# ctx ahead of x, and the transform matrices ahead of the other constants, in the loads of batch 0

**Trace summary.** The page is one execution under the profiler, slowest core; times in us unless marked ns, Lnnn a source line. Parts: engine busy times, 40 slices in busy tenths (PEclk is TensorE's granted clock), DMA queues, the critical chain, the costliest instruction groups (busy, mean ns, idle before and its releaser), DMA issues.

```text
span 1302.8 us, 23564 instructions
## 1 busy us (share of the span) xinstructions
PE 1226.1 (94%) x7408; PEld 1101.9 (85%) x7408; DVE 958.7 (74%) x2272; ACT 731.2 (56%) x1452; POOL 598.6 (46%) x584
## 2 busy tenths in 40 slices
PE   3589999999999998869999999999999999999996
PEld 2468888888888887758999999999999999999986
DVE  2788888888888887478577668767866876786664
ACT  5755656666556552366565556556555655565551
POOL 2565555555555653244345345434533553454321
PEclk8799999999999999989999999999999999999999
DMA  7323333333332230342011101110100111011000
GB/s 247 115 73 90 90 101 94 108 108 121 89 89 89 89 89 33 130 130 80 21 47 50 49 32 64 48 48 32 64 32 32 64 48 48 32 64 33 33 17 33
DMA packets 42971, 93.10 MB, mean 71 GB/s; under 512 B 4784, under 2 KB 22320, under 8 KB 42928
## 3 DMA queue, kind: packets, MB, share of 16 engines
q1 hardware_dynamic: 42928, 92.57, 22.5%
HBM read 63.13 MB, written 16.78 MB: 61 GB/s over the span
## 4 chain that ended last, share of the span: by engine, by line
PE 42%; DVE 10%; issue 4%; ACT 2%; DVEq 0%; POOL 0%; ACTq 0%; POOLq 0%
PE ps_t L1597 6%; PE ps_f L102 5%; PE ps_f L103 5%; PE ps_f L104 5%; PE ps_o L102 4%; PE ps_o L103 3%; PE ps_o L104 3%; DVE neg_row_max L1415 3%; PE ps_s L102 3%; PE ps_s L104 3%; PE ps_s L103 3%; DVE bn L1380 1%; DVE probs_t_lo L1429 1%; DVE x L1441 1%; DVE y_t_lo L1446 1%
## 5 line engine op out<-in xcount | busy, mean ns | idle before, releaser
L1194 POOL TENSOR_SCALAR probs<-probs,row_inv,tanh_gates 128x1024 f32<-128x1024 f32 x128 | 153.7, 1201 | 226.9 <-DVE row_inv L1422 226.9
L1278 ACT ACTIVATE probs_t_hi<-ps_t 128x512 fp32r<-128x512 f32 x256 | 138.6, 594 | 119.2 <-PE ps_t L1597 119.2
L1415 DVE TENSOR_REDUCE neg_row_max<-ps_s 128x1 f32<-128x1024 f32 x128 | 155.6, 1215 | 59.1 <-PE ps_s L104 58.8
L1269 ACT ACTIVATE probs<-ps_s,neg_row_max 128x1024 f32<-128x1024 f32 x128 | 143.4, 1120 | 64.8 <-DVE neg_row_max L1415 64.8
L1429 DVE TENSOR_TENSOR probs_t_lo<-ps_t,probs_t_hi 128x512 fp32r<-128x512 f32 x256 | 163.9, 682 | 9.7 <-ACT probs_t_hi L1278 9.5
L102 PE MATMUL ps_o<-probs_t_hi,v_t_lo 128*128 128x256 f32 x512 | 152.8, 298 | 4.5 <-DVE x L1441 4.5
L1597 PEld LDWEIGHTS ps_t<-ident,probs 128*128 128x128 f32 x1024 | 117.7, 142 | 42.9 <-POOL probs L1194 15.1
L1597 PE MATMUL ps_t<-ident,probs 128*128 128x128 f32 x1024 | 139.2, 277 | 13.6 <-DVE probs_t_lo L1429 7.0
L103 PE MATMUL ps_o<-probs_t_lo,v_t_hi 128*128 128x256 f32 x512 | 145.6, 284 | 0.0
L104 PE MATMUL ps_o<-probs_t_hi,v_t_hi 128*128 128x256 f32 x512 | 145.3, 284 | 0.0
L102 PE MATMUL ps_f<-a_w_hi,y_t_lo 128*128 128x384 f32 x368 | 127.3, 346 | 1.9 <-DVE y_t_lo L1446 1.6
(11 more groups left out here) (236 smaller groups left out, 3360.0 us busy)
## 6 DMA issues: line engine op xcount, KB each, us to landing
ctx<-in_ctx SPq DMA_DIRECT2D x17, 512.0 KB, 5.3
x_ln<-in_x SPq DMA_DIRECT2D x16, 512.0 KB, 3.5
x_res<-in_x SPq DMA_DIRECT2D x16, 512.0 KB, 6.3
x_dram<-x SPq DMA_DIRECT2D x16, 512.0 KB, 5.5
ctx_stage<-in_ctx_t SPq DMA_DIRECT2D x16, 512.0 KB, 3.5
x2in<-x_dram SPq DMA_DIRECT2D x16, 512.0 KB, 3.2
ctx_stage<-in_ctx SPq DMA_DIRECT2D x15, 512.0 KB, 4.0
out<-z SPq DMA_DIRECT2D x15, 512.0 KB, 2.6
```

What stands on the lines that cost most here:

```text
L1194: nc.gpsimd.tensor_scalar(pr[n % 2][:, :], pr[n % 2][:, :], rinv[:, n:n + 1], tg[:, 0:1], ALU.mult, ALU.mult).then_inc(prob_r, 1)
L1269: nc.scalar.activation(pr[n % 2][:, :], ps_s[n % 2][:, :], ACT.Exp, bias=nmx[:, n:n + 1], accum_out=rsum[:, n:n + 1]).then_inc(exp_r, 1)
L1278: nc.scalar.activation(pth[g % 2][:, 4 * h:4 * h + 4, (n % GT) * P:(n % GT + 1) * P], ps_t[h][:, :].rearrange("p (k t) -> p k t", t=P), AC ...
L1415: nc.vector.tensor_reduce(nmx[:, n:n + 1], ps_s[n % 2][:, :], AX.X, ALU.max, negate=True).then_inc(max_r, 1)
```

**Starting point.**

| What | Value |
|---|---|
| median of 3 runs | 1305.75 us (1305.41 to 1307.56) |
| the profiled execution's own time | 1304.63 us |
| its span, first to last instruction | 1302.8 us |
| TensorE busy over the span | 1226.1 us (94%) |
| TensorE busy in 0 to 10 us | 0.00 us |
| in 10 to 20, 20 to 30, 30 to 40 us | 4.51, 3.57, 6.88 us |
| in 40 to 50, 50 to 60, 60 to 70 us | 4.88, 4.08, 8.91 us |
| in 70 to 80, 80 to 90, 90 to 100 us | 6.59, 10.00, 10.00 us |
| in 100 to 120 us | 20.00 us |
| first TensorE product starts | 12.82 us |

**Task.**

```python
def _autocorrelation(Q, K, V):          # Q = layernorm(x), K = V = ctx
    ...
    qf = jnp.fft.fft(q, axis=2)
    kf = jnp.fft.fft(k, axis=2)
    corr = jnp.fft.ifft(qf * jnp.conj(kf), axis=2).real
    topk = int(C * np.log(L))
    w, idx = jax.lax.top_k(corr.transpose(0, 1, 3, 2), topk)
    w = jax.nn.softmax(w, axis=-1)
    ...
x = x + jnp.tanh(g_xattn[0]) * _L0_xattn_ref(_layernorm(x, axis=-1), ctx_4096, ctx_4096)
x = x + jnp.tanh(g_ffn[0]) * _L0_ffn_ref(_layernorm(x, axis=-1), ...)
x = x + jnp.tanh(g_xattn[1]) * _L1_xattn_ref(ctx_4096, _layernorm(x, axis=-1), ctx_4096)
x = x + jnp.tanh(g_ffn[1]) * _L1_ffn_ref(_layernorm(x, axis=-1), ...)
```

**Patch.** Batch 0's loads are reordered: ctx, transform matrices, x, then the other constants, which now count on a semaphore of their own that TensorE waits for ahead of the first correlation. ScalarE splits ctx first, then the matrices, and waits only for the matrices' load there; GpSimd does the low part of ctx ahead of the mean of x. Later batches are as before.

```diff
-        consts_in, gates_in, small_in, gbias_in = sem("consts_in"), sem("gates_in"), sem("small_in"), sem("gbias_in")
+        consts_in, cst_in, gates_in, small_in, gbias_in = sem("consts_in"), sem("cst_in"), sem("gates_in"), sem("small_in"), sem("gbias_in")
...
# sync engine
             def period(b, s):
-                if ahead(b + 2):
+                if at(b, -2):
+                    load_c(0)
+                elif ahead(b + 2):
                     load_xq(b + 2)
                     load_c(b + 2)
                 if at(b, -2):
                     sp.dma_start(kc[:, 0:N_SPLIT * P].rearrange("p (n f) -> p n f", f=P),
                                  consts[:, 0:N_SPLIT, :]).then_inc(consts_in, 16)
-                    sp.dma_start(cst[:, :, :], consts[:, N_SPLIT:IDENT, :]).then_inc(consts_in, 16)
-                    sp.dma_start(ident[:, :], consts[:, IDENT, :]).then_inc(consts_in, 16)
+                    load_xq(0)
+                    sp.dma_start(cst[:, :, :], consts[:, N_SPLIT:IDENT, :]).then_inc(cst_in, 16)
+                    sp.dma_start(ident[:, :], consts[:, IDENT, :]).then_inc(cst_in, 16)
...
# GpSimd
                 if ahead(b + 2):
+                    if at(b, -2):
+                        c_low(0)
                     x_mean(b + 2)
-                    c_low(b + 2)
+                    if not at(b, -2):
+                        c_low(b + 2)
                     x_rstd(b + 2)
...
# ScalarE
                 if at(b, -2):
-                    act.wait_ge(consts_in, 48)
+                    c_high(0)
+                    act.wait_ge(consts_in, 16)
                     nc.scalar.activation(fh[:, :, :], kc[:, 0:N_SPLIT * P].rearrange("p (n f) -> p n f", f=P),
                                          ACT.Copy).then_inc(f_hi, 1)
...
                 if ahead(b + 2):
                     x_sum(b + 2)
-                    c_high(b + 2)
+                    if not at(b, -2):
+                        c_high(b + 2)
                     x_squares(b + 2)
...
# TensorE
             def correlate(b):
+                if not over(b, 1):
+                    pe.wait_ge(cst_in, 32)
                 for h in range(2):
...
             def period(b, s):
                 if at(b, -2):
-                    pe.wait_ge(consts_in, 48)
                     pe.wait_ge(f_lo, 1)
```

**Forecast.** The prediction took a chain through loads, ScalarE and GpSimd to bound the first 16 us, not TensorE. From 1305.75 us it took 3.1 for the earlier copy of v_re and added 0.3 for clock: about 1302.9 us, range 1301.2 to 1305.0.

**After the run.** The edit hardly moved the run time (-0.2%).

With the change the kernel takes 1303.39 us (median of 20 runs, 1301.93 to 1304.76), the kernel before 1306.15 us (20 runs, 1304.17 to 1307.56). The ratio is 0.998 with a 95% interval of 0.9974 to 0.9987: 1.7 to 3.4 us faster, 2.76 us between the medians. The span of the profiled execution fell from 1302.8 to 1300.5 us.

The account below looks back on a forecast made before the run.

Parts of the forecast that it names:

- What bounds the start: First 16 us: a chain through loads, ScalarE and GpSimd bounds the kernel, not TensorE, whose first product starts at 12.8 us.
- TensorE's start about 5 us earlier: TensorE's first transform of batch 0: starts about 5 us earlier, but 2 us only lengthen its wait for the copy.
- The size of the lead: ScalarE's copy of v_re, batch 0: starts near 13.3 us instead of 16.41, 3.1 us earlier.
- the load of x: Batch 0's load, now third: lands about where the matrices did, 6.6 us, so the sum of x runs 6.7 to 7.9.
- That the lead is kept to the end: After the start: copies, weight splits and products hang on the chain, so the 3.1 us should last to the end.
- The clock: Second transform: may run slow after longer idling, up to 1.4 us for six matmuls; 0.3 us taken off on average.
- The sum: Whole kernel: 1305.75 - 3.1 + 0.3 = about 1302.9 us.
- Slower by more TensorE work at half clock: Pipeline fill: half clock for 10 us more, some 5 us of work, less 3: 1308.5 us; slower by over 0.2%, chance 0.05.

**Why the kernel became faster, and where the prediction was right and wrong.**

The main cause is that the split of ctx, its high part on ScalarE and its low part ctx_lo on GpSimd, no longer stands in the chain that normalizes batch 0's x. Before, ctx_lo (2.34 us) began at 10.34 us and ended at 12.68, so the rstd began at 12.76, though the sum of squares that it needs had been ready at 11.39. Now ctx_lo is over at 7.7 us, before the sum of x is, and the rstd begins at 10.27, 0.15 us behind the squares. That is 1.2 us of the 2.56 us by which x is normalized earlier in the first of two traces of each kernel (11.62 instead of 14.18 us). Another 0.4 us is the high part, which the squares no longer queue behind on ScalarE, and 0.9 us is the earlier start of the sum of x (7.27 instead of 8.17 us): it no longer waits until the last of the constants has landed and the matrices are split, only for x itself. In the second trace of each kernel the two shares of ctx are 1.6 us together as well, but the sum is only 0.5 us earlier, as x landed later there, and x is normalized 2.09 us earlier (12.29 instead of 14.38). The copy of the first transform, the second transform and the whole filling of the pipeline stand behind that step.

With one more GpSimd subtraction of 2.34 us put ahead of the rstd, and all else as in the change, x was normalized at 14.74 us and the kernel took 1305.25 us against 1305.86 before (ratio 0.9986 to 1.0004), though TensorE still started 4.3 us early. With the change it is 1303.39 against 1306.15. So the gain goes with the chain of x. A share of TensorE's early start is not seen in the trace, but the times alone would leave room for up to 1.8 us.

**What bounds the start: right.** The prediction said that the loads, ScalarE and GpSimd bound it, not TensorE, and that of TensorE's start about 5 us earlier 2 us would only lengthen its wait. It started 4.4 us earlier and then idled 4.45 us instead of 2.67, 1.8 us more. It was 4.4 and not 5 because VectorE's low part of the matrices, on which the first product waits, took 2.51 us beside ctx_lo instead of 0.82; that cost nothing.

**The size of the lead, 3.1 us at the copy of v_re: too large.** Against the first trace of before the two traces of the change show 2.56 and 1.88 us; from mean to mean of two traces each (16.52 less 14.19) it is 2.3. The step that failed is the load of x. The prediction had it ready for the sum at 6.7 us, the place where the matrices had landed; it took 5.6 to 6.3 us from its issue at 1.64, and the sum began at 7.27, 7.94, 7.56, 7.96 and 7.87 us in the five traces with the new loads. From there on the chain had the length that was forecast: 4.35 us from the sum to x_ln, against 4.4 in the forecast (6.7 to 11.1).

The forecast left a second thing out. On ScalarE a tanh of the gates stands directly ahead of the normalization of x, and it waits for four small loads, the last of which landed at about 11.5 and 11.8 us in the two traces of the change. With the gates as late as that, the 11.1 us of the forecast would not have been met with x ready at 6.7 us either. In the first trace of the change the tanh started at 11.50 and the rstd was done at 11.58. Whether the tanh behind the normalization would let more of the lead through was not tried.

**That the lead is kept to the end: right for the kernel, not in every execution.** Where two executions of before and after had the same clock in the second transform, the lead was 2.72 us in batch 1 and 2.64 us at the last store, with TensorE's busy time the same (1225.1 and 1225.2 us), so that gain is idle time that went. The second trace of the change lost 1.6 us against the first between 62 and 92 us and ended with a span of 1302.9 us, no better than before. It is the medians (20 runs each, and 10 more of the changed kernel at 1303.91 us) that show the gain.

**The clock: it fell as feared, but whether the change is to blame stays open.** The prediction took 0.3 us off, since the second transform might fall to the lower level after a longer idle time. It did: its products took 0.63 us instead of 0.40, which cost 1.0 us. But the kernel before does the same in some executions: traced again it had 0.63 us too and was 1.0 us later there. So the lower level is at least in part a spread that the kernel before has as well; it moved the lead of one pair of traces between 1.2 and 2.6 us. The traces are too few to say more. After 2.63 to 2.67 us of idling one of three had the upper level, after 4.2 to 7.5 us none of four, and after 1.68 us, with nine unused products filling the wait, the only one did. The Trainium skill, "TensorE: Matmul & The Clock Gate", section "What's actually happening", says that the number of products at the lower clock varies between runs of one and the same kernel; the two traces of before agree: in the second transform only the last product took 0.63 us in the first trace, and every product that follows the first did in the second.

**The sum.** 1305.75 less 3.1 plus 0.3 gave 1302.9, a gain of 2.85 us; measured were 1303.39, a gain of 2.76 over the 1306.15 us of before in the same series. That the two are so close is in part luck. The lead at the start is some 2.3 us instead of 3.1 (x landed 0.6 to 1.3 us later than forecast), so with the 0.3 us for the clock the sum would have given a gain of 2.0 us. What made up for it is not shown; that before pays for the lower clock too is one candidate. The 2.0 and the 2.3 us both lie inside the interval (1.7 to 3.4 us).

**Slower by more TensorE work at half clock: did not come.** The forecast gave 1308.5 us for it, though its own terms, 5 us more and 3 less, add up to about 1307.8. No median came near either.

How the gain divides between the two halves of the change is only partly settled. With the new order of steps alone the kernel took 1304.24 us, with the new loads alone 1304.31, both against 1305.86 and both with the new semaphore, and the intervals (0.7 to 3.0 and 0.3 to 2.6 us) do not tell them apart. The traces do, one each: the copy of v_re came 1.6 us earlier with the order of steps alone, 0.3 us earlier with the loads alone, and 2.56 and 1.9 us earlier with both (13.85 and 14.53 against 16.41). The 1.55 us that the loads alone gained in the medians is more than their trace accounts for, and this is not explained.

**What to carry to other kernels.**

In a filling pipeline, look for a long operation that stands between two short links of a chain on an in-order engine: here 2.34 us of GpSimd work for TensorE sat between a mean and an rstd that everything waited for, and held the rstd up by 1.2 us. Starting the main engine earlier brought no gain that could be measured here while the step behind its first result stayed where it was. List what else stands ahead of the step that you bring forward, small operations with a load of their own too: the tanh of the gates could start only 0.1 us before the rstd was done. When gains are of 2 us in 1300, compare traces at fixed steps (the same operation of batch 1, of batch 3, the last store), and trace both kernels twice, or the clock of a single execution is read as an effect of the edit.

**What the runs showed of the hardware that was not expected.**

- A VectorE subtraction of two operands in SBUF did not run beside GpSimd's operations. VectorE's f_lo took 0.82 us with GpSimd idle, and 2.51 us (5.88 to 8.39 us) when GpSimd's ctx_lo held 5.37 to 7.71 us: it ended 0.68 us behind ctx_lo. GpSimd's mean of x took 0.69 us instead of 0.24 with f_lo beside it. The Trainium skill, "SBUF — State Buffer", section "SBUF: two separate sides", calls the port pair that the two engines share an exclusive lock, held for the whole instruction, not a split of bandwidth; the end of f_lo 0.68 us behind ctx_lo agrees, in all four traces with the new loads and the new order of steps. In the change this cost nothing, as TensorE's first transform had 2.5 us to spare, but it was half a microsecond on the path of the kernel with the new order of steps alone.
- The load of x, third in the row, was ready for ScalarE at times between 7.27 and 7.96 us in five executions with the same row of loads: 0.7 us of spread from the first loads alone.
- The clock rose late or early in the same stretch near 585 us, which moved all later work by 1.4 us: late in the first trace of before and with the new order of steps alone, early in the other six traces.
